# Joining the first attention step to the score stage of a graph network, with a running maximum

## Time and profile before

| | |
|---|---|
| time, median of 3 runs | 8187.78 us (8184.23 to 8223.08) |
| time of the profiled execution | 8184.4 us |
| its span in the profile | 8182.7 us |
| TensorE matmul busy | 2930.3 us, 36% of the span |
| VectorE busy | 3843.0 us, 47% |
| ScalarE busy | 2782.9 us, 34% |
| GpSimd busy | 4642.1 us, 57% |
| mean granted TensorE clock | 0.623 |

### The profile page before, as it was taken

One profiled execution on the slowest core, in us unless ns is written; L12 is line 12 of the kernel. 1 busy time (PEld: TensorE's weight loads), 2 busy tenths in 40 slices (PEclk: granted clock), 3 DMA queues, 4 the chain that ended last, 5 costly groups with the idle time before them and its releaser, 6 DMA issues. The chain is left out here.

```text
span 8182.7 us, 60050 instructions
## 1 busy us (share of the span) xinstructions
PE 2930.3 (36%) x12038; PEld 2003.5 (24%) x12038; DVE 3843.0 (47%) x11048; ACT 2782.9 (34%) x8873; POOL 4642.1 (57%) x4606
## 2 busy tenths in 40 slices
PE   0598349932553013233552012241000005687000
PEld 0344324432432012233441012241000004454000
DVE  7354325476225642255226542275342127577357
ACT  2355225556113432244215332252000007343036
POOL 0377677765773577713771777704777750675720
PEclk9899779865555555565555555565555557787555
DMA  3011501185111332264111422184231127221133
GB/s 136 20 37 36 199 20 37 37 192 141 25 24 45 96 78 47 47 200 143 24 24 64 92 67 48 44 271 142 44 50 37 35 68 214 52 49 33 49 132 130
DMA packets 597092, 660.58 MB, mean 81 GB/s; under 512 B 370160, under 2 KB 439058, under 8 KB 596764
## 3 DMA queue, kind: packets, MB, share of 16 engines
q1 hardware_dynamic: 451660, 501.94, 19.3%
q0 software_dynamic: 145104, 155.24, 10.7%
HBM read 363.35 MB, written 302.63 MB: 81 GB/s over the span
## 5 line engine op out<-in xcount | busy, mean ns | idle before, releaser
L1954 POOL DMA_INDIRECT step_rows<-EG,ptrS x784 | 795.1, 1014 | 248.2 <-issue 197.0
L696 PE MATMUL spline_psV<-spline_Wr,spline_scaled 128*128 128x320 f32 (+1 forms) x2352 | 827.5, 480 | 0.0
L2010 ACT ACTIVATE step_share<-step_run,rz 128x64 f32<-128x64 f32 x2352 | 591.9, 335 | 451.4 <-DVE step_run L2052 451.4
L719 ACT ACTIVATE spline_tmp<-spline_psV,hat 128x64 f32<-128x64 f32 x1960 | 421.9, 337 | 447.9 <-PE spline_psV L696 447.9
L2036 DVE SCALAR_TENSOR_TENSOR step_rows<-hdst,step_rows 128x256 f32<-128x256 f32 x392 | 149.3, 423 | 896.1 <-DMA step_rows<-EG,ptrS 896.1
L2240 DVE SCALAR_TENSOR_TENSOR deg_run<-deg_run,tabD_keep,deg_rows 128x64 f32<-128x64 f32 x585 | 167.8, 287 | 681.9 <-DMA deg_rows<-EG,ptrD 507.3
L696 PEld LDWEIGHTS spline_psV<-spline_Wr,spline_scaled 128*128 128x128 f32 (+1 forms) x2352 | 397.2, 195 | 362.3 <-issue 240.1
L557 POOL DMA_INDIRECT att_rs<-HH,att_islot x392 | 402.8, 1027 | 142.8 <-issue 120.4
L557 POOL DMA_INDIRECT att_rd<-HH,att_islot x392 | 401.1, 1023 | 133.0 <-issue 110.9
L653 POOL DMA_INDIRECT byD<-spline_run,tabD_endown x392 | 391.6, 999 | 138.6 <-issue 113.0
L2185 POOL DMA_INDIRECT deg_rows<-EG,ptrD x392 | 399.3, 1019 | 123.9 <-issue 118.9
(11 more groups left out here) (632 smaller groups left out, 9257.2 us busy)
## 6 DMA issues: line engine op xcount, KB each, us to landing
EG<-step_share SPq DMA_DIRECT2D x196, 256.0 KB, 2.1
byD<-sort_z SPq DMA_DIRECT2D x25, 528.0 KB
hidden_agg<-byD SPq DMA_DIRECT2D x25, 528.0 KB, 8.2
H<-hidden_hrow SPq DMA_DIRECT2D x25, 528.0 KB, 7.3
HH<-nfirst_rout SPq DMA_DIRECT2D x25, 528.0 KB, 2.9
HH<-nent_rout SPq DMA_DIRECT2D x25, 528.0 KB
runs<-spline_run SPq DMA_DIRECT2D x98, 132.0 KB, 1.7
byS<-sort_z SPq DMA_DIRECT2D x25, 512.0 KB
```

What stands on the lines that cost most here:

```text
L696: ins = nc.tensor.matmul(psV[q % 2][:, j, 0:K * D], scaled[0:k, g % 2, c, t * P:(t + 1) * P], Wr[0:k, c, :, :].rearrange("k b o -> k (b o) ...
L719: nc.scalar.activation(tmp[:, q % 2, j, b, :], psV[q % 2][:, j, b * D:(b + 1) * D], ACT.Copy, scale=hat1[:, 2 * q + j, b:b + 1]).then_inc( ...
L1954: nc.gpsimd.indirect_dma_start(out=rows[:, r, t, :], out_offset=None, in_=EG[:, :], in_offset=bass.IndirectOffsetOnAxis(ap=ptrS[:, at:at + ...
L2010: nc.scalar.activation(share[:, q, t, hd * D:(hd + 1) * D], run[:, q, t, hd * D:(hd + 1) * D], ACT.Copy, scale=rz[:, g * GR + t, hd:hd + 1 ...
```

```diff
...
                                     AX.X, ALU.add).then_inc(s_res, 1)
-def attention_scores(nc, name, A, layer, T, N, HH, srcS, dstS, ident, srel, score, hdst, ptrS):
...
+def attention_scores(nc, name, A, layer, T, N, HH, srcS, dstS, ident, srel, score, pair, ptrS, tab, top, total, ends, EG):
+    NG = T // GR
     with Stage(nc, name) as s:
...
+        low = s.sb("low", [P, 2, 2, GR, 2])
+        ex = s.sb("ex", [P, 2, 2, GR, 2])
+        decay = s.sb("decay", [P, GR, 2])
+        inv = s.sb("inv", [P, SHORT, GR, 2])
+        term = s.sb("term", [P, GR, 2 * D])
+        run = s.sb("run", [P, SHORT, GR, 2 * D])
+        share = s.sb("share", [P, SHORT, GR, 2 * D])
+        before = s.sb("before", [P, 2 * D])
...
+            dense = EG[1:P * T + 1, :].rearrange("(p t) d -> p t d", t=T)
+            for g in range(NG):
+                sp.wait_ge(s_share, 2 * GR * (g + 1))
+                sp.dma_start(dense[:, g * GR:(g + 1) * GR, :], share[:, g % SHORT, :, :]).then_inc(s_kept[g % SHORT], 16)
+            for q in range(SHORT):
+                sp.wait_ge(s_kept[q], 16 * len(range(q, NG, SHORT)))
+            sp.wait_ge(s_zo, 16)
         @block.gpsimd
         def _(pool):
...
+            last = pool.to_reg(N - 1)
+            for g in range(NG):
+                if g >= RING:
+                    pool.wait_ge(s_xt, 2 * (g - RING + 1))
+                for at in range(g * GR, g * GR + GR):
+                    nc.gpsimd.indirect_dma_start(
+                        out=pair[:, at, 0:ROW], out_offset=None, in_=HH[:, :],
+                        in_offset=bass.IndirectOffsetOnAxis(ap=srcS[:, at:at + 1], axis=0),
+                        bounds_check=last, oob_is_err=False).then_inc(s_got[g % RING], 16)
+                    nc.gpsimd.indirect_dma_start(
+                        out=pair[:, at, ROW:2 * ROW], out_offset=None, in_=HH[:, :],
+                        in_offset=bass.IndirectOffsetOnAxis(ap=dstS[:, at:at + 1], axis=0),
+                        bounds_check=last, oob_is_err=False).then_inc(s_got[g % RING], 16)
         @block.tensor
         def _(pe):
             pe.wait_ge(s_w, 64)
...
+            for g in range(NG + 1):
+                if g < NG:
+                    pe.wait_ge(s_got[g % RING], 32 * GR * (g // RING + 1))
+                    if g >= 2:
+                        pe.wait_ge(s_xc, 2 * (g - 1))
+                    for t in range(GR):
+                        nc.tensor.transpose(psX[g % 2][:, t, 0, :], pair[:, g * GR + t, 0:D], ident[:, :])
+                        ins = nc.tensor.transpose(psX[g % 2][:, t, 1, :], pair[:, g * GR + t, ROW:ROW + D], ident[:, :])
+                        if t % 2:
+                            ins.then_inc(s_xt, 1)
+                if g:
+                    k = g - 1
+                    pe.wait_ge(s_xc, 2 * (k + 1))
+                    if k >= 2:
+                        pe.wait_ge(s_th, 2 * (k - 1))
+                    for t in range(GR):
                         for n in range(2):
...
+                            ins = nc.tensor.matmul(psS[k % 2][:, t, n * P:(n + 1) * P], xT[:, k % 2, t, n, :], w[:, n, :],
                                                    start=True, stop=True)
...
+                        if t % 2:
+                            ins.then_inc(s_mm, 1)
         @block.scalar
         def _(act):
...
+            def exponents(k):
+                act.wait_ge(s_low, 3 * (k + 1))
+                if k >= 2:
+                    act.wait_ge(s_run, 2 * GR * (k - 1))
+                nc.scalar.activation(ex[:, k % 2, :, :, :], low[:, k % 2, :, :, :], ACT.Exp).then_inc(s_exp, 1)
+            def shares(k):
+                q = k % SHORT
+                act.wait_ge(s_inv, k + 1)
+                act.wait_ge(s_run, 2 * GR * (k + 1))
+                if k >= SHORT:
+                    act.wait_ge(s_kept[q], 16 * (k // SHORT))
+                for t in range(GR):
+                    for hd in range(2):
+                        nc.scalar.activation(share[:, q, t, hd * D:(hd + 1) * D], run[:, q, t, hd * D:(hd + 1) * D],
+                                             ACT.Copy, scale=inv[:, q, t, hd:hd + 1]).then_inc(s_share, 1)
+            for g in range(NG + 2):
+                if g < NG:
+                    for half in range(2):
+                        act.wait_ge(s_xt, 2 * g + half + 1)
+                        if g >= 2:
+                            act.wait_ge(s_mm, 2 * (g - 1))
+                        cut = slice(2 * half, 2 * half + 2)
+                        nc.scalar.activation(xT[:, g % 2, cut, :, :], psX[g % 2][:, cut, :, :], ACT.Copy).then_inc(s_xc, 1)
+                    if g >= 2:
+                        act.wait_ge(s_prod, g - 1)
+                    for half in range(2):
+                        act.wait_ge(s_mm, 2 * g + half + 1)
+                        nc.scalar.activation(th[:, g % 2, 2 * half:2 * half + 2, :], psS[g % 2][:, 2 * half:2 * half + 2, :],
+                                             ACT.Tanh).then_inc(s_th, 1)
+                if 1 <= g <= NG:
+                    exponents(g - 1)
+                if g >= 2:
+                    shares(g - 2)
         @block.vector
         def _(dve):
+            st = Steps(dve, s_dve)
+            def scores(g):
+                at = slice(g * GR, (g + 1) * GR)
+                dve.wait_ge(s_got[g % RING], 32 * GR * (g // RING + 1))
+                nc.vector.tensor_copy(ptrS[:, at], pair[:, at, ROW + D]).then_inc(s_ptr, 1)
+                dve.wait_ge(s_th, 2 * (g + 1))
+                if g:
+                    dve.wait_ge(s_four, g)
+                nc.vector.tensor_tensor(prod[:, :, :], th[:, g % 2, :, :],
+                                        bcast(att[:, :, :].rearrange("p n d -> p (n d)"), 1, GR), ALU.mult).then_inc(s_prod, 1)
+                dve.wait_ge(s_prod, g + 1)
+                st.wait()
+                nc.vector.tensor_reduce(s4[:, :, :], prod[:, :, :].rearrange("p g (q d) -> p g q d", d=D),
+                                        AX.X, ALU.add).then_inc(s_four, 1)
+                dve.wait_ge(s_four, g + 1)
+                st.link(nc.vector.tensor_tensor(s2[:, :, :], s4[:, :, 0:2], s4[:, :, 2:4], ALU.add))
+                st.link(nc.vector.tensor_tensor(s2[:, :, :], s2[:, :, :], srel[:, at, 2 * layer:2 * layer + 2], ALU.add))
+                st.link(nc.vector.scalar_tensor_tensor(score[:, at, :], s2[:, :, :], 0.01, s2[:, :, :], ALU.mult, ALU.max))
+                for hd in range(2):
+                    st.did(nc.vector.tensor_tensor_scan(top[:, g * GR + 1:g * GR + GR + 1, hd], tab["neg"][:, at],
+                                                        score[:, at, hd], top[:, g * GR, hd:hd + 1], ALU.add, ALU.max))
+                st.wait()
+                if g >= 2:
+                    dve.wait_ge(s_exp, g - 1)
+                peak = top[:, g * GR + 1:g * GR + GR + 1, :]
+                nc.vector.tensor_tensor(low[:, g % 2, 0, :, :], top[:, g * GR:g * GR + GR, :], peak,
+                                        ALU.subtract).then_inc(s_low, 1)
+                nc.vector.tensor_tensor(low[:, g % 2, 1, :, :], score[:, at, :], peak, ALU.subtract).then_inc(s_low, 1)
+                dve.wait_ge(s_low, 3 * g + 1)
+                nc.vector.tensor_scalar(low[:, g % 2, 0, :, :], low[:, g % 2, 0, :, :], 0.0, None, ALU.min).then_inc(s_low, 1)
+            def sums(k):
+                at, q = slice(k * GR, (k + 1) * GR), k % SHORT
+                dve.wait_ge(s_exp, k + 1)
+                if k:
+                    dve.wait_ge(s_run, 2 * GR * k)
+                for hd in range(2):
+                    st.did(nc.vector.tensor_tensor(term[:, :, hd * D:(hd + 1) * D], pair[:, at, ROW:ROW + D],
+                                                   bcast(ex[:, k % 2, 1, :, hd], 2, D), ALU.mult))
+                st.link(nc.vector.tensor_tensor(decay[:, :, :], ex[:, k % 2, 0, :, :], bcast(tab["keep"][:, at], 2, 2),
+                                                ALU.mult))
+                if k >= SHORT:
+                    dve.wait_ge(s_share, 2 * GR * (k - SHORT + 1))
+                for t in range(GR):
+                    m = k * GR + t
+                    if m:
+                        dve.wait_ge(s_run, 2 * m)
+                    prev = run[:, (m - 1) // GR % SHORT, (m - 1) % GR, :] if m else before[:, :]
+                    for hd in range(2):
+                        nc.vector.scalar_tensor_tensor(run[:, q, t, hd * D:(hd + 1) * D], prev[:, hd * D:(hd + 1) * D],
+                                                       decay[:, t, hd:hd + 1], term[:, t, hd * D:(hd + 1) * D],
+                                                       ALU.mult, ALU.add).then_inc(s_run, 1)
+                for hd in range(2):
+                    first = total[:, k * GR - 1, hd:hd + 1] if k else 0.0
+                    st.did(nc.vector.tensor_tensor_scan(total[:, at, hd], decay[:, :, hd], ex[:, k % 2, 1, :, hd], first,
```

(151 more changed lines are left out.)

## The result

| | before | with the change |
|---|---|---|
| median time | 8186.0 us (8181.11 to 8223.08, 4 runs) | 7959.45 us (7946.53 to 7971.21, 4 runs) |
| ratio | | 0.9713, 95% interval 0.968 to 0.9747 |
| span of the profiled execution | 8182.7 us | 7965.6 us |

The account below looks back on a forecast made before the run. GpSimd's one-by-one indirect gathers were taken to bound the score stage. Per layer -114 (pass) - 18 (gathers) + 10 (tail) + 8 (new block) = -114, twice -228: 7960 us, 8 times in 10 between 7920 and 8050.

Parts of the forecast that it names:

- the first attention step's own pass: Between softmax and carry, on VectorE and ScalarE alone: leaves the path, its work going beside the gathers, -114 us a layer.
- the 228 us that it added up: Whole kernel: -114 - 18 + 10 + 8 = -114 us a layer, twice, giving 7960 us.
- the new block that joins the maxima: New block added by the change: costs about 8 us a layer.
- 8.7 us for a group of four tiles: Score stage: VectorE's estimated work per group, under the gathers' 10.6 us, so GpSimd still sets the pace.
- the way to a slower kernel: Score stage: VectorE's dependent chain, with ScalarE's exponents inside, takes 13.1 us a group, not 10.6: 8200 us; slower 0.02.
- the ten small operations ahead of the exponents: VectorE's work in each score-stage group: about ten small operations before the exponents, 2.2 us.
- The four dependent pairs of sums: VectorE's work in each score-stage group: four dependent pairs of 64 wide sums, 1.7 us.
- the gathers' pace: Score stage without index copies: 1.33 us a gather as in later steps, 10.6 a group, 522 a layer, 18 less.
- The tail: End of the score stage: two groups of scores and sums follow the last gather, 10 us longer a layer.

## Why the time came out as forecast, and which terms of the sum did not

**The forecast.** It said that the score stage is paced by GpSimd's gathers, that the first attention step's own pass, 114 us a layer, goes off the path because its work fits beside them, and that the kernel would take 7960 us. It took 7959.45 us (median of 4) after 8186.0, a ratio of 0.9713 with an interval of 0.968 to 0.9747. That the total came within 1 us is partly luck: two of its terms missed in opposite directions, and the traces' two layers bear out 210 of the 228 us that it added up.

**The main cause is the pass that left the path.** Before, 114.2 us passed in each layer from the softmax's last result to the first matmul of the carry, on VectorE and ScalarE alone, while GpSimd issued nothing. After, it is 6.6 us, with the new block that joins the maxima in it. That is -107.6 us a layer where the forecast had -106 (-114 and +8). With everything of the change kept except this (the score stage in plain groups with one table, but the first step again as a pass behind the softmax) the kernel took 8154.3 us, so 195 of the 227 us hang on it. Some 32 us remain for the way the score stage is written now; in the two layers' traces they are 22.

**The room beside the gathers was there.** The forecast put VectorE at 8.7 us for a group of four tiles (its terms add up to 8.55) and the gathers at 10.6. Measured, a group takes 11.2 us and VectorE waits 3.8 of them for the tanh, so its work is 7.4 us. That gathers pace the stage with the sums and without them is shown by their stretch in layer 0: 549.1 us in both kernels, though VectorE is busy for 63% of the time in one and 28% in the other. What the forecast named as the way to a slower kernel, VectorE's chain at 13.1 us a group, did not come near. Its estimate of VectorE's work was high mainly in the ten small operations ahead of the exponents, put at 2.2 us: between the reduction and the multiplications of the rows, with the running maximum's scans in it, 1.34 us pass (2209.68 to 2211.02 in the timeline). The four dependent pairs of sums were put too low, at 1.7 us for 2.03.

**The step that missed is the gathers' pace.** The forecast took 1.33 us a gather from the later steps, which are written out in the same way, and so 522 us a layer, 18 less than it reckoned for before. Measured were 549.1 us, 1.40 each, and 5.4 more than the 543.8 before. The missing index copies did save their part, 24 us a layer (18 of idle time and the rest copying). But the gathers themselves went from 401 to 430 us, as one in nearly every group of eight took some 1.75 instead of 1.00 us: the one that starts while VectorE multiplies the tanh with the attention weights, an instruction of 1024 elements and 1.22 us with both inputs in SBUF. With that product as four instructions of 256 elements, the same arithmetic, the gathers took 519.4 us and the kernel 7912.2; with the product left out, 515.6 us and 7897.3. So this interference costs the changed kernel some 30 us a layer in the gathers' stretch (47 us for both layers by the medians), and the pace that was forecast is what the kernel reaches without it. The later steps were a poor witness: their VectorE instructions are 256 elements wide at most. In layer 0 of the changed kernel none of their gathers took more than 1.25 us, as none did beside the product in pieces of that width.

**Why it strikes in every group now.** The product starts when the tanh is done, and the tanh hangs on the landing of the group's last gather by a path of nearly fixed length: in layer 0 the product starts 18.9 to 19.2 us behind the end of that gather's instruction, in all groups but the first and the last. So the product falls on the same place among the following gathers each time: the held gather is always the seventh of its eight, and all those of layer 0 started 0.23 to 0.46 us into the product. Before, with products of 512 elements (0.69 us) that started at changing places, 28 gathers were over 1.1 us (25 of them started inside a product) instead of 47, and all 392 took 10.5 us beyond 1.00 us each instead of 39.

**The tail missed in the other direction.** The forecast added 10 us to the tail, the stretch between the last gather and the softmax, for the two groups of scores and sums that follow the last gather. It is 32.1 us, 1.8 less than before (33.9): the old stage had to wait for a whole chunk of 14 tiles and then worked through it; with the new stage 18 us of tail are left when the sums are taken out, and the sums bring 14. The forecast named what is added and did not take off what the smaller groups save.

In sum a layer was forecast at -18 + 10 + 8 - 114 = -114 us and measured, in layer 0, at +5.4 - 1.8 + 0.4 - 107.6 = -103.6 and in layer 1 at -106.4. The remaining 17 us between the two layers' 210 us and the medians' 227 are not in these stretches, and no cause for them is shown: the spans of the two profiled executions differ by 217 us, 7 of them ahead of the first gather, and the changed kernel's own runs lie up to 25 us apart.

## What to carry to other kernels

A pass that stands alone on the path while another engine is idle can be worth doing beside a stage that this other engine paces, even where a running maximum and a later correction have to be paid for it: here 6.6 us of joining and 14 us of tail for 114 us of pass. Before counting on the pace of a list of GpSimd's gathers, look at what VectorE runs beside them: here one product of 1.22 us with two inputs in SBUF lengthened a gather by up to 0.98 us, and as the stage hangs on the gathers themselves it met one in nearly every turn. Cutting it into four gave 47 us of 7960 for 0.2 us more work a group.

## What the runs showed of the hardware

- An indirect gather issued by GpSimd takes 1.00 us, and 1.64 to 1.98 us when it starts 0.11 to 0.46 us into a VectorE product of 1024 float32 elements with both inputs in SBUF. It then ends 0.86 to 0.90 us behind the product's end, whatever its start: so in all 118 gathers over 1.1 us that started inside a product, in layer 0 of the kernel before (25, products of 512), the changed one (47) and the one with the first step put back as a pass (46). Right behind the product's start there is no hold: in both layers of the kernel before, the 11 that started 0.01 to 0.04 us into a product took 1.00 us, and the four that started 0.05 us into one took 1.51 to 1.52. A reduction of the same length, with one input, held none of the 56 gathers that started 0.05 to 0.46 us into it (1.01 us at most). The Trainium skill, in "SBUF — State Buffer", section "Who interferes with whom", says that an instruction of VectorE with two SBUF inputs contends with an instruction of GpSimd that reads SBUF. The page's "Summary: rules for kernel authors" adds that the second of the two to issue is blocked until the first finishes; by that rule, the trace agrees, as the gather reads its row numbers from SBUF. The section "Who interferes with whom" also tells of a probe in which `tensor_tensor` did not stall DMA; for these gathers the measurement decides, and it does, by up to 0.98 us. That it is the read of the row numbers that waits was not tried by itself.
- The hold ends with each instruction: with four products of 256 elements, one behind the other, no gather took more than 1.24 us, and one that started 0.13 us into the first was over ahead of the end of the fourth.
